# Decoder layers with shared score pads, two feed-forward input pairs, new engine orders and no filler products

### Which function is being tuned?

```python
h = _ln(x, ln1_g, ln1_b)
q = (h @ sa_wq + sa_bq) * scale; k = h @ sa_wk + sa_bk; v = h @ sa_wv + sa_bv
q, k = _apply_rope(q), _apply_rope(k)
x = x + (_attn(q, k, v, causal=True) @ sa_wo + sa_bo)
h = _ln(x, ln2_g, ln2_b)
q = (h @ ca_wq + ca_bq) * scale; k = y @ ca_wk + ca_bk; v = y @ ca_wv + ca_bv   # y is ctx
q, k = _apply_rope(q), _apply_rope(k)
x = x + (_attn(q, k, v, causal=False) @ ca_wo + ca_bo)
h = _ln(x, ln3_g, ln3_b)
x = x + (gelu(h @ fc1_w + fc1_b) @ fc2_w + fc2_b)          # fc1 256x1024, fc2 1024x256
# second layer: x attends to ctx
scores = einsum('bsd,btd->bst', x, ctx)
ti = softmax(scores) @ ctx
out = tanh(concat([x, ti]) @ trans_W + trans_b) + x
```

### What was edited?

- **Pads.** The ring `pads` holds two parts per entry where it held four. Query pads are written over the key pads, and both passes read parts 0 and 1.
- **Feed-forward inputs.** `h3_hi` and `h3_lo` become rings of two.
- **Rings.** Context rows (RC) go from 8 to 10 entries, `cw` from 4 to 6, `x2b` from 4 to 6.
- **Orders.** The step lists of all engines, their waits, and the table of banks are new.
- **Fillers.** No engine list calls `warm` or `warm_end` any more (66 products before).

```diff
-RC = 8
+RC = 10
-NB = {'parts_s': 2, 'parts_c': 1, 'cw': 4, 'vaug_s': 3, 'vaug_c': 4, 'xres_s': 2, 'xres_c': 4, 'x3t': 1}
+NB = {'parts_s': 2, 'parts_c': 1, 'cw': 6, 'vaug_s': 3, 'vaug_c': 4, 'xres_s': 2, 'xres_c': 4, 'x3t': 1, 'x2b': 6, 'h3': 2}
...
 SETUP = {
-    "pe": ("cm_sv", "cm_sqk", "nb_sqk", "nb_sv", "cm_cq", "nb_cq", "fold1", "bf1m", "fold2",),
-    "dve": ("init", "reps", "masks", "cen_sv", "cen_sqk", "lo_sv", "lo_sqk", "b_sqk", "sel", "b_sv", "cen_cq", "vbt", "lo_cq", "b_f1", "lo_f2", "b_cq", "lo_f1", "b_out",),
+    "pe": ("cm_sv", "cm_sqk", "nb_sv", "nb_sqk", "fold1", "cm_cq", "nb_cq", "fold2", "bf1m",),
+    "dve": ("reps", "init", "cen_sv", "lo_sv", "cen_sqk", "sel", "lo_sqk", "b_sv", "b_sqk", "masks", "vbt", "cen_cq", "b_out", "b_cq", "lo_cq", "b_f1", "lo_f2", "lo_f1",),
...
-        pads = {c: ring(f"pads_{c}", [P, 4, KC, M, P], NB[f"parts_{c}"], F32R) for c in "sc"}
+        pads = {c: ring(f"pads_{c}", [P, 2, KC, M, P], NB[f"parts_{c}"], F32R) for c in "sc"}
...
-        h3_hi, h3_lo = [sb(f"h3_{p}", [P, KC, M * P], F32R) for p in ("hi", "lo")]
+        h3_hi, h3_lo = [ring(f"h3_{p}", [P, KC, M * P], NB["h3"], F32R) for p in ("hi", "lo")]
...
             def scores(c, t, turned):
 
                 hi, lo = (2, 3) if turned else (0, 1)
-                pad_hi, pad_lo = (2, 3) if turned else (0, 1)
-                for n, (a, b) in enumerate(((hi, pad_hi), (lo, pad_hi), (hi, pad_lo))):
+                for n, (a, b) in enumerate(((hi, 0), (lo, 0), (hi, 1))):
...
-            pe.wait_ge(*setup("cen_sv")); nb_sqk_(0); pe.wait_ge(*setup("cen_sqk")); nb_sv_(0)
-            pe.wait_ge(*setup("hi_sqk")); warm(5); pe.wait_ge(*setup("lo_sqk")); qk_(0); warm(6)
-            pe.wait_ge(ld["wc"], 16); pe.wait_ge(*setup("b_sqk")); cm_cq_(0); warm(2); pe.wait_ge(s["tqk"], 1)
...
+            pe.wait_ge(*setup("cen_sv")); nb_sv_(0); nb_sqk_(0); pe.wait_ge(*setup("lo_sqk")); qk_(0)
+            pe.wait_ge(*setup("b_sqk")); vs_(0); pe.wait_ge(s["tqk"], 1); fold1_(0); pe.wait_ge(ld["wc"], 16)
...
-            pe.wait_ge(s["fexp"], 14); y_c_(14); pvc0_(15); pe.wait_ge(s["expc1"], 16); pvc1_(15); warm_end(8)
-            pe.wait_ge(s["norm_c"], 16); y_c_(15); trfa_(13); trx3_(14); warm_end(10); trx3_(15); warm_end(4)
-            f1a_(14); pe.wait_ge(s["fatt_t"], 14); f1a_(15); f1b_(14); pe.wait_ge(s["gela"], 15); f1b_(15); f2a_(14)
...
+            pe.wait_ge(s["zt_c"], 16); p2c_(15); f1a_(12); pvc0_(15); pe.wait_ge(s["expc1"], 16); pvc1_(15)
+            f1a_(13); pe.wait_ge(s["ot_c"], 16); f1b_(12); pe.wait_ge(s["norm_c"], 16); pe.wait_ge(s["gela"], 13)
+            y_c_(15); f2a_(12); pe.wait_ge(s["gelb"], 13); trx3_(14); pe.wait_ge(s["x2"], 16); f1b_(13)
...
-                    last = act.activation(pad(c, t)[:, 2:4, :, a, :], part(c, t)[:, 0:2, :].bitcast(F32).rearrange("p x (j q) -> p x j q", j=KC),
+                    last = act.activation(pad(c, t)[:, :, :, a, :], part(c, t)[:, 0:2, :].bitcast(F32).rearrange("p x (j q) -> p x j q", j=KC),
```

More of the change, by code:

```diff
@@ L105, in build @@
         ct_f = [rows_in[:, R + i, :].rearrange("p (k q) -> p k q", k=KC) for i in range(RC)]
-        cw_x2b = sb("cw_x2b", [P, NB["cw"] + R, E])
+        cw_x2b = sb("cw_x2b", [P, NB["cw"] + NB["x2b"], E])
         cw = [cw_x2b[:, i, :] for i in range(NB["cw"])]
-        x2b = [cw_x2b[:, NB["cw"] + i, :] for i in range(R)]
+        x2b = [cw_x2b[:, NB["cw"] + i, :] for i in range(NB["x2b"])]
         vaug = {c: ring(f"vaug_{c}", [P, H * VW + VW], NB[f"vaug_{c}"]) for c in "sc"}
@@ L280, in _ @@
-            sp.wait_ge(s["fs"], 8); ldc_(15); ldxt_(14); store_(7); ldc_(14); ldx_(15); store_(6); store_(8)
-            ldxt_(15); store_(9); store_(10); store_(12); store_(11); store_(13); store_(14); store_(15)
+            l_wv_(0); l_par_(0); l_wqk_(0); ldx_(0); ldxt_(0); ldx_(1); l_bq_(0); l_cst_(0); l_vb_(0); ldxt_(1)
+            ldxt_(2); l_wc_(0); l_wo_(0); ldx_(2); l_bias_(0); sp.wait_ge(*setup("lo_sqk")); l_wf1_(0)
+            sp.wait_ge(*setup("nb_sqk")); ldc_(0); l_wf2_(0); ldx_(3); l_wt1_(0); l_wt2_(0); ldc_(3)
@@ L563, in _ @@
[L563 to L567, removed]
@@ new lines, in _ @@
+            cm_cq_(0); pe.wait_ge(s["v_s"], 1); nb_cq_(0); pe.wait_ge(s["addqk"], 1); trs_(0)
+            pe.wait_ge(*setup("cen_cq")); qk_(1); pe.wait_ge(s["l_s"], 1); vs_(1); pe.wait_ge(s["kh_s"], 1); p1s_(0)
+            pe.wait_ge(ld["wo"], 32); pe.wait_ge(s["v_s"], 2); fold2_(0); pe.wait_ge(s["xt_lo"], 3); qk_(2)
+            pe.wait_ge(*setup("b_out")); trzs_(0); pe.wait_ge(s["zt_s"], 1); p2s_(0); pe.wait_ge(s["addqk"], 2)
+            trs_(1); pe.wait_ge(ld["wf1"], 16); bf1m_(0); pe.wait_ge(s["tqk"], 3); pvs0_(0); pvs1_(0)
@@ new lines, in _ @@
+            pe.wait_ge(*setup("lo_ckv")); kvc_(0); pe.wait_ge(s["ot_s"], 1); vs_(2); pe.wait_ge(s["kh_s"], 2)
+            p1s_(1); y_s_(0); pe.wait_ge(s["x1"], 1); trs_(2); pe.wait_ge(s["v_c"], 1); trzs_(1)
+            pe.wait_ge(*setup("lo_t2")); vcw_(0); pe.wait_ge(s["zt_s"], 2); trx2_(0); p2s_(1)
+            pe.wait_ge(s["x2t_lo"], 1); qc_(0); pe.wait_ge(s["l_s"], 3); pvs0_(1); pe.wait_ge(s["exps1"], 2)
+            pvs1_(1); p1s_(2); pe.wait_ge(s["ct_lo"], 2); vcw_(1); pe.wait_ge(s["addqc"], 1); trc_(0); qk_(3)
@@ new lines, in _ @@
+            pe.wait_ge(s["l_c"], 1); vs_(3); pe.wait_ge(s["kh_c"], 1); p1c_(0); pe.wait_ge(s["v_s"], 4); y_s_(1)
+            pe.wait_ge(s["cw"], 2); kvc_(1); pe.wait_ge(s["maxc0"], 1); trzc_(0); trx2_(1); pe.wait_ge(s["zt_c"], 1)
+            p2c_(0); pe.wait_ge(s["v_c"], 2); trzs_(2); pe.wait_ge(s["x2t_lo"], 2); qc_(1)
+            pe.wait_ge(s["ct_lo"], 3); vcw_(2); pe.wait_ge(s["zt_s"], 3); pe.wait_ge(s["addqk"], 4); trs_(3)
+            pe.wait_ge(s["expc1"], 1); p2s_(2); pe.wait_ge(s["l_s"], 4); pvc0_(0); pvc1_(0)
@@ new lines, in _ @@
+            pe.wait_ge(s["v_c"], 7); trx3_(3); pe.wait_ge(s["x2t_lo"], 6); trf_(1); p1s_(6)
+            pe.wait_ge(s["h3_lo"], 4); trfa_(0); qc_(5); pe.wait_ge(s["fatt_t"], 1); fs_(1); fy_(0)
+            pe.wait_ge(s["tqc"], 6); vs_(7); pe.wait_ge(s["ftan"], 1); pvc0_(4); pvc1_(4); pe.wait_ge(s["v_s"], 8)
+            trzs_(6); vcw_(6); pe.wait_ge(s["addqc"], 6); pe.wait_ge(s["zt_s"], 7); trc_(5); p2s_(6)
+            pe.wait_ge(s["l_c"], 6); trfa_(1); f1a_(2); pe.wait_ge(s["cw"], 7); pvs0_(6); pe.wait_ge(s["exps1"], 7)
@@ new lines, in _ @@
+            pe.wait_ge(s["zt_s"], 10); trs_(10); f2a_(5); pe.wait_ge(s["maxc1"], 9); p2s_(9)
+            pe.wait_ge(s["l_s"], 11); trzc_(8); pe.wait_ge(s["gelb"], 6); qk_(11); y_c_(7); pe.wait_ge(s["hlb"], 6)
+            f2b_(5); pe.wait_ge(s["tqk"], 12); pvs0_(9); pe.wait_ge(s["exps1"], 10); pvs1_(9)
+            pe.wait_ge(s["x3"], 5); trf_(4); trx3_(6); p2c_(8); pe.wait_ge(s["x3t"], 5); fs_(4); y_s_(9)
+            pe.wait_ge(s["h3_lo"], 7); vs_(11); trx2_(9); pe.wait_ge(s["fexp"], 5); pvc0_(8)
@@ new lines, in _ @@
+            f2a_(6); pe.wait_ge(s["addqc"], 11); pe.wait_ge(s["v_c"], 12); trc_(10); f1a_(7)
+            pe.wait_ge(s["v_s"], 13); vcw_(11); pe.wait_ge(s["l_c"], 11); y_c_(8); pe.wait_ge(s["kh_c"], 11)
+            p1c_(10); pe.wait_ge(s["gela"], 8); trzs_(11); f2b_(6); pe.wait_ge(s["zt_s"], 12); f1b_(7)
+            pe.wait_ge(s["maxc1"], 11); p2s_(11); pe.wait_ge(s["x2"], 9); trzc_(10); f2a_(7)
+            pe.wait_ge(s["addqk"], 13); pe.wait_ge(s["zt_c"], 11); trs_(12); kvc_(12); pe.wait_ge(s["hlb"], 8)
@@ new lines, in _ @@
+            pe.wait_ge(s["tqk"], 14); fy0_(6); pe.wait_ge(s["zt_s"], 13); trf_(7); fy_(6)
+            pe.wait_ge(s["addqc"], 12); trc_(11); pe.wait_ge(s["x3t"], 8); fs_(7); p2s_(12)
+            pe.wait_ge(s["l_c"], 12); qk_(14); pe.wait_ge(s["fexp"], 8); vcw_(12); pe.wait_ge(s["norm_c"], 11)
+            y_c_(10); pe.wait_ge(s["cw"], 13); pvs0_(12); pe.wait_ge(s["exps1"], 13); pvs1_(12); p1c_(11)
+            pe.wait_ge(s["x2"], 11); trfa_(7); pe.wait_ge(s["ot_s"], 13); trx3_(9); vs_(14)
+            pe.wait_ge(s["fatt_t"], 8); fy0_(7); fy_(7); pe.wait_ge(s["h3_lo"], 10); trs_(13)
@@ new lines, in _ @@
+            pe.wait_ge(s["zt_c"], 15); trx3_(12); pe.wait_ge(s["x2"], 14); trf_(10); trx2_(15); p2c_(14)
+            pe.wait_ge(s["x2t_lo"], 16); qc_(15); pe.wait_ge(s["x3t"], 11); pe.wait_ge(s["h3_lo"], 13); fs_(10)
+            vcw_(15); pe.wait_ge(s["tqc"], 16); pvc0_(14); pe.wait_ge(s["expc1"], 15); pvc1_(14)
+            pe.wait_ge(s["fexp"], 11); pe.wait_ge(s["addqc"], 16); trc_(15); pe.wait_ge(s["ot_c"], 15); fy0_(10)
+            trfa_(10); pe.wait_ge(s["l_c"], 16); trf_(11); pe.wait_ge(s["kh_c"], 16); p1c_(15)
@@ new lines, in _ @@
+            pe.wait_ge(s["hlb"], 13); f2b_(12); pe.wait_ge(s["gela"], 14); fy0_(11); f2a_(13)
+            pe.wait_ge(s["gelb"], 14); trx3_(15); trfa_(11); pe.wait_ge(s["hlb"], 14); f2b_(13); f1a_(14)
+            pe.wait_ge(s["x3"], 13); trf_(12); fy_(11); pe.wait_ge(s["x3t"], 13); f1b_(14)
+            pe.wait_ge(s["gela"], 15); fs_(12); pe.wait_ge(s["x3"], 14); f2a_(14); pe.wait_ge(s["gelb"], 15)
```

(93 more changed lines are left out.)

808 lines of the change are left out of this document (336 added, 472 removed), and 14 rows, old and new, of the table BANK_OF.

### Where does the old version spend its time?

One profiled execution on the slowest core, in us unless ns is written; L12 is line 12 of the kernel. 1 busy time (PEld: TensorE's weight loads), 2 busy tenths in 40 slices (PEclk: granted clock), 3 DMA queues, 4 the chain that ended last, 5 costly groups with the idle time before them and its releaser, 6 DMA issues. The chain is left out here.

```text
span 481.1 us, 13605 instructions; the slowest of 8 cores (477.8 to 481.1 us)
## 1 busy us (share of the span) xinstructions
PE 442.3 (92%) x5530; PEld 361.5 (75%) x5530; DVE 365.4 (76%) x765; ACT 300.1 (62%) x616; POOL 145.6 (30%) x248
## 2 busy tenths in 40 slices
PE   4979998999999999899899999999999997997896
PEld 3667776798768877788678877887779875975694
DVE  4988999786997789968879598869886888645421
ACT  1146465497666946786758745776768665763364
POOL 0461252420353125501462052503533154010401
PEclk9988999999999999999999999999999999997899
DMA  6780010200000011001101000010000000000000
GB/s 181 204 286 2 1 35 3 57 1 25 1 25 1 13 35 46 1 24 36 42 20 53 3 13 12 17 31 1 25 1 1 12 14 1 2 3 0 24 0 34
DMA packets 11551, 15.48 MB, mean 32 GB/s; under 512 B 1376, under 2 KB 9952, under 8 KB 11232
## 3 DMA queue, kind: packets, MB, share of 16 engines
q1 hardware_dynamic: 11488, 14.60, 10.1%
HBM read 12.50 MB, written 2.10 MB: 30 GB/s over the span
## 5 line engine op out<-in xcount | busy, mean ns | idle before, releaser
L1503 POOL TENSOR_TENSOR rstd<-bmv,eps_t 128x1 f32<-128x1 f32 x48 | 11.2, 232 | 195.1 <-DVE bmv L943 130.4
L834 DVE TENSOR_REDUCE z_c<-sc 128x8 f32<-128x1024 f32 x32 | 38.0, 1214 | 3.6 <-PE sc L388 3.5
L834 DVE TENSOR_REDUCE z_s<-sc 128x8 f32<-128x1024 f32 x32 | 38.8, 1216 | 2.3 <-PE sc L375 2.2
L1258 ACT ACTIVATE pt_c<-sc 128x1024 f32<-128x1024 f32 x32 | 31.6, 1022 | 11.7 <-PE sc L398 11.6
L388 PE MATMUL sc<-pads_c,parts_c 32*128 32x256 f32 x768 | 32.1, 297 | 4.4 <-ACT zt_c L1237 1.8
L1258 ACT ACTIVATE pt_s<-sc 128x1024 f32<-128x1024 f32 x32 | 31.6, 1025 | 4.3 <-PE sc L375 3.8
L388 PEld LDWEIGHTS sc<-pads_c,parts_c 32*128 32x128 f32 x768 | 25.9, 188 | 11.1 <-ACT zt_c L1237 4.2
L388 PE MATMUL sc<-pads_s,parts_s 32*128 32x256 f32 x768 | 31.9, 297 | 0.7 <-DVE z_c L834 0.5
L388 PEld LDWEIGHTS sc<-pads_s,parts_s 32*128 32x128 f32 x768 | 25.4, 187 | 7.2 <-issue 3.9
L1505 POOL TENSOR_TENSOR rstd<-rstd,mhalf 128x1 f32<-128x1 f32 x48 | 27.2, 566 | 3.8
L1499 POOL TENSOR_TENSOR qkf_s<-tqk,consts 128x512 f32<-128x512 f32 x16 | 21.6, 1349 | 16.6 <-DVE tqk L813 16.6
(11 more groups left out here) (308 smaller groups left out, 1499.4 us busy)
## 6 DMA issues: line engine op xcount, KB each, us to landing
rows_in<-in_x SPq DMA_DIRECT2D x16, 128.0 KB, 2.3
xt_f<-in_x_t SPq DMA_DIRECT2D x16, 128.0 KB, 2.1
rows_in<-in_ctx_t SPq DMA_DIRECT2D x16, 128.0 KB, 2.9
out<-o_out SPq DMA_DIRECT2D x16, 128.0 KB, 2.0
cw_x2b<-in_w_f SPq DMA_DIRECT2D x1, 1024.0 KB, 7.2
hid_x<-in_w_f SPq DMA_DIRECT2D x1, 1024.0 KB, 10.9
pt_c<-in_w_c SPq DMA_DIRECT2D x1, 768.0 KB, 8.4
bias_rows<-in_rows SPq DMA_DIRECT2D x1, 768.0 KB, 11.3
```

Of the source, the lines that this page charges most:

```text
L834: return dve.tensor_reduce(z[c][:, :].rearrange("p (r b) -> p r b", r=G)[:, 2 * h:2 * h + 2, 0:G], sc[:, 2 * h:2 * h + 2, :].rearrange("p ...
L1258: return act.activation(pt[c][:, 2 * half:2 * half + 2, :, :].rearrange("p r g q -> p r (g q)"), sc[:, 2 * half:2 * half + 2, :], ACT.Exp)
L1503: pool.tensor_tensor(rstd[k - 1][:, :], bmv[k - 1][:, 1:2], eps_t[:, :], ALU.add).then_inc(var[k], 1)
```

### How long did it take before?

| | before |
|---|---|
| median of 3 runs | 484.66 us (482.41 to 485.46) |
| the profiled execution's own time | 483.01 us |
| its span, slowest core | 481.1 us (cores 477.8 to 481.1) |
| TensorE busy, share of the span | 442.3 us, 92% |
| VectorE, ScalarE, GpSimd busy | 365.4, 300.1, 145.6 us |
| mean granted TensorE clock of the slowest core | 0.977 |
| HBM traffic | 30 GB/s over the span |

### What happened to the run time?

New time over old: 0.9399, so faster.

The changed kernel took 455.15 us (median of 4 runs, 452.53 to 456.68) where the kernel before, run beside it, took 484.03 us (482.41 to 485.46). The ratio is 0.9399, with an interval of 0.9344 to 0.9453: 29 us faster. The prediction said 474 us, and its range began at 462.

The account below looks back on a forecast made before the run. The prediction took TensorE to bound the kernel in the middle, with VectorE leading only in the setup. Its terms, 1.5 + 2 + 2 + 2 + 2.5, summed to about 10 us saved, giving 474 us, between 462 and 487.

Parts of the forecast that it names:

- TensorE bounds the middle, and what can be won is its 61 us of idle and filler time: TensorE busy 293.6 of 306 us from 84 to 390 us; some 420 us of its work remain, 61 us are attackable.
- Fillers out alone win 1 to 2 us: Deleting all 22.0 us of TensorE fillers, few on the path, wins 1 to 2 us where they outlast the wait.
- Middle, 2 us: Of about 12 us idle in the middle, a second pair of h3 tiles and longer rings may free 2 us.
- Start, 2 us: In the setup, which follows VectorE, the new orders win about 2 us.
- End, 4.5 us: Feed-forward of tiles 12 and 13 in the last cross attention's gaps saves half of about 4 us clock, 2 to 3 us waits.
- Query pads stay hidden: ScalarE's query pads, 1.4 us a tile and side, wait for first-pass scores but should hide beside VectorE's 2.4 us of maxima.
- The clock as the way to a slower kernel: Without fillers, half clock in start and end adds 10 us or more, ending near 491 us; slower by over 1%: 0.16.
- The prediction's sum, 10 us: Gain over the whole kernel: 1.5 + 2 + 2 + 2 + 2.5, about 10 us.

### Why was the prediction wrong: the orders were worth 21 to 33 us where it gave them 8.5, the fillers' removal nothing by itself?

The main cause of the measured 29 us is the new order of the same steps, over all engine lists, setup and loads among them. It lets cross attention run ahead and keeps feed-forward work back, so that TensorE has independent products to run while a tile's serial steps pass through VectorE and ScalarE. Four kernels show it, with the median of each:

| | with the 66 fillers | without fillers |
|---|---|---|
| old order | 484.0 us | 488.4 us |
| new order (and new buffers) | 462.6 us | 455.2 us |

By column the new order is worth 21 or 33 us; by row, taking fillers out costs 4 us in the old order and wins 7 us in the new. Three of the buffers that came with the order have no part in it: the changed kernel with one pair of feed-forward inputs, four `x2b` and eight context rows took 454.7 us. The `cw` ring of 6 is a condition of the new order, which writes a tile's `cw` 31 to 63 steps before the entry four tiles back has been read. With a ring of 4 in lists ordered by a simple rule the time was the same (499.5 us against 499.9 to 502.9); what the ring is worth in the new order wasn't measured, and the shared pads weren't undone.

The largest single piece found is the placement at the end. With only the feed-forward of tiles 12 and 13 put ahead of the last cross attention again, in one block, the changed kernel took 471.1 us, 16 us more (12 to 20). Some 10 of them arise behind that attention; some 6 arise in the block itself, which the kernel before doesn't have, so the 16 us aren't a plain share of the 29. The account of the two traces says the same: weighed by the work done in each stretch, an estimate, the start gave 1.5 us, the middle 7.5 and the stretch from 390 us on 18.8. Which moves gave the middle its part, no run isolates. Late feed-forward alone isn't it: in lists ordered by a simple rule it was 18 us faster than early (500.8 against 518.9 us), yet 46 us slower than the changed kernel with the same operations.

Point by point:

- **TensorE bounds the middle, and what can be won is its 61 us of idle and filler time.** Right, with a smaller sum. Fillers overlap their neighbours, so the time without a product of the reference was 54.9 us, and the products' own time 426 us, not 420. The lost time fell to 30.3 us.
- **Fillers out alone win 1 to 2 us.** Wrong in sign: 4 us slower (ratio 1.0083, 1.0055 to 1.0112). The step priced the fillers' run time beyond the waits, and there it was near: idle and filler time together fell by 2.9 us. But its sum left out the clock. Without fillers the same products were busy 434.7 us, against 426.2, and the old order's stretch from 455 to 465 us was granted 0.50 of full clock, the 1.2 GHz level, behind a stretch with TensorE busy 2.35 of 5 us.
- **Middle, 2 us.** The term was mis-sized, and its cause wrong: idle time fell by 5.3 us, and the whole gain is 7.5 (estimate), from the order. The second pair of feed-forward inputs and the longer `x2b` and context rings gave nothing.
- **Start, 2 us.** About right in size, 1.5 us (3 on the middle one of the eight cores; both estimates), though not as a sum of parts. Idle and filler time there fell by 7.5 us. TensorE's first long wait for VectorE stayed (5.8 us in both traces); a second, for the query and key rows (`qkf_s`), went from 3.3 to 0.4 us. But TensorE's products took nearly all of it back: 729 of them were busy 69.5 us, where 723 had been busy 62.0, at a granted clock of 0.90 against 0.96. That the two nearly cancel, the prediction didn't foresee.
- **End, 4.5 us.** This is the step that failed most. The mechanism was right, feed-forward of tiles 12 and 13 standing in the last cross attention's gaps, but the term was mis-sized: from 390 us on there is 11.7 us less of idle and filler time, and the whole gain is 18.8 us (estimate). It was worked out from the 10 us around 440 us alone. With the eight steps put ahead again, the stretch from 390 us to the end had 10.9 us more of waits and 5.7 us of longer products, more than three times the term.
- **Query pads stay hidden.** Nothing speaks against it. ScalarE waits 3.0 us in all for the first pass of cross attention's scores, and 4.1 us for that of self attention's, where it waited 0.0 before; TensorE's idle time ahead of cross attention's score products went from 4.4 to 2.9 us. No run puts the separate pads back.
- **The clock as the way to a slower kernel.** It came true for the old order, where taking the fillers out lowered the granted clock from 0.96 to 0.90 in the first 84 us and from 0.92 to 0.87 from 390 us on. In the changed kernel the fall came in the start; these are 36 to 44 us:

```profile
36.00:40.00 4.00, 4.00 (x21) 4.00 (x20) 4.00 (x6) 3.96 (x6) 3.23 (x3) 0.50 0.42 106
40.00:44.00 4.00, 4.00 (x41) 3.31 (x42) 3.71 (x6) 2.75 (x3) 2.02 (x2) 0.50 0.09 33
```

TensorE is full there, with each product at half speed. But the missing fillers aren't the reason: with all 66 put back into the new order the slowest core's first 84 us were granted 0.90 as well. Between the cores it makes a small difference: the one with the highest clock (0.995) took 449.9 us, and the one with the lowest (0.981) 453.2. In the tail the clock stayed at 1.00 without any filler, since real work filled it: with the eight feed-forward steps moved ahead, the same products from 390 us on were granted 0.93. In its Part 1, "The HAM clock gate", the page "TensorE: Matmul & The Clock Gate" of the Trainium skill says that the array clock falls to 1.2 GHz with idleness and that activity releases it to 2.4. The rows of the tail agree: 0.50 in the old order without fillers, 1.00 in the new.

The prediction's sum, 10 us, was a list of the waits visible in a few short windows. The better frame was at hand in it: all the idle and filler time, of which the order removed nearly a half. In the section "Optimization Strategy" of the page "Perfetto Trace Analysis", the Trainium skill says that where the most contended engine changes over time, interleaving the regimes may gain beside work within each. The trace agrees: behind the last cross attention's second pass TensorE lost 12.5 of 37.1 us before (31.6 us busy, 6.9 of them with fillers alone), and 6.6 of 44.2 us after.

### What carries over to other kernels?

Price an order by all the time in which the bounding engine is idle or runs fillers, stretch by stretch, not by a few single waits; here it fell from 54.9 to 30.3 us, and the tail gave most. Set the work done in a stretch beside it: in the first 84 us 7.5 us less of lost time came to a gain of only 1.5 us, since the products ran at a lower clock. Hold back independent work of earlier tiles so that it stands among the last tiles' serial chains: moving eight such steps ahead of the last attention, in one block, cost 16 us. Judge fillers only together with the order: in one with gaps they kept the mean clock at 0.977, against 0.957, and were worth 4 us; in one without gaps they cost 7 us.
